# Value block copied by ScalarE and summed by a selection matrix, batch 0's keys and values made during the expert scatter, experts' first weights loaded by tile for 23 tiles

## What was changed

In the first attention the copy of the value block goes from VectorE to ScalarE, one unit earlier; the four transposes of 128 columns become matmuls with a matrix of ones and zeros that picks and sums the four partial blocks (16 columns each), and VectorE's reduction goes away. In the experts' block W1 is no longer held whole: SyncE loads a tile's W1 into its buffer once the hidden matmuls of two tiles before are done, and there are 23 tiles, eleven pairs and one. Context rows, keys and values of batch 0 are made in the experts' block, behind the routing; the tokens are counted behind the third of those jobs. In the cross-attention the gathered results are added batch by batch, batch 0 first, the rest between the copies of the queries; sums over the feed-forward's weights move into the loop of batch 0.

```diff
-        ... VALUES, COPY_VALUES, TURN_OUT, GATHER = ... 16, 16, 18, 18
+        ... VALUES, COPY_VALUES, TURN_OUT, GATHER = ... 16, 15, 18, 18
@@ first attention: TensorE, ScalarE, VectorE
-                        mm = pe.transpose(value_ps[:, q * P:(q + 1) * P], value_part[:, q * P:(q + 1) * P], ident[:, :])
+                        mm = pe.matmul(value_ps[:, q * DH:(q + 1) * DH], value_part[:, q * P:(q + 1) * P], gather_cols[:, :], start=True, stop=True)
...
+                def copy_values(b, w):
+                    act.wait_ge(S["values"], b * HEADS + w // TOK_TILES + 1)
+                    act.copy(value_part[:, :], value_ps[:, :]).then_inc(S["value_copied"], 1)
...
+                dve.tensor_reduce(gather_cols[:, :], ident[:, :].rearrange("p (g d) -> p d g", g=4)[:, 0:DH, :], AX.X, ALU.add).then_inc(S["sel_ready"], 1)
...
-                    dve.tensor_copy(value_part[:, :], value_ps[:, :]).then_inc(S["value_copied"], 1)
...
-                    dve.tensor_reduce(o_sum[:, :, :], value_ps[:, :].rearrange("p (q g d) -> p q d g", q=TOK_TILES, g=4)[:, :, 0:DH, :],
-                                      AX.X, ALU.add).then_inc(S["gathered"], 1)
...
-                    own.done(dve.tensor_tensor(o_heads[:, h, :, :], o_sum[:, :, :],
-                                               row_inv[:, h, 0, :]. ... , ALU.mult))
+                    dve.tensor_tensor(o_heads[:, h, :, :], value_ps[:, 0:TOK_TILES * DH].rearrange("p (q d) -> p q d", d=DH),
+                                      row_inv[:, h, 0, :]. ... , ALU.mult).then_inc(S["gathered"], 1)
@@ experts: sizes and jobs
-SLOT_TILES = 24
+SLOT_TILES = (ALL_TILES * P - 1) // P + EXPERTS
+PAIR_TURNS = SLOT_TILES // 2
+        KV_JOBS = [("ctx", 0), ("ctx", 1)] + [("k", f) for f in range(PAIRS)] + [("v", f) for f in range(8)]
+        COUNT_AFTER, ROOT_AFTER, N_BEFORE_ROOT = 3, 5, 10
@@ experts: SyncE
-                for e in range(EXPERTS):
-                    sp.dma_start(w1_all[:, e * DK:(e + 1) * DK, :], ...).then_inc(S["all_w1_in"], 16)
+                def load_w1(r, e):
+                    sp.dma_start(w1[:, r, :]..., A["L0_ffn_W1"][bass.ds(e, 1)]...).then_inc(S[f"w1_ready{r}"], 16)
...
+                    for r in range(2):
+                        sp.wait_ge(S[f"h_mm{r}"], i + 1)
+                        load_w1(r, following[r])
@@ experts: TensorE, behind the router's logits
+                for n in range(len(KV_JOBS)):
+                    if n == COUNT_AFTER:
+                        count_tokens()
+                    keys_and_values(n)
+                pe.wait_ge(S["kv_copied"], len(KV_JOBS))
...
+                expert_last = load_owner(slice(SLOT_TILES - 1, SLOT_TILES))
+                hidden(PAIR_TURNS, 0)
+                down(PAIR_TURNS, 0, expert_last)
@@ experts: VectorE
-                    dve.tensor_copy(w1[:, r, :], w1_all[:, bass.ds(e * DK, DK), :]...).then_inc(S[f"w1_ready{r}"], 1)
@@ cross-attention: TensorE, VectorE
-                for j in EARLY:
+                for j in LATENT:
                     job(0, True, j)
...
+                do(add_experts(0))
+                moments_of(TILES_0)
+                second_variance(1, TILES_0)
+                both_scales(2, TILES_0)
+                ready_lat(0, True)
...
+                REST_AFTER = {JOB_AT["q", 0]: 0, JOB_AT["q", 1]: 1, JOB_AT["q", 3]: 2, JOB_AT["q", 4]: 3, JOB_AT["q", 5]: 4, JOB_AT["q", 7]: 5}
...
                         copy_job(b, j)
+                        if first and j in REST_AFTER:
+                            rest_of_tokens(REST_AFTER[j])
```

More of the change, by code:

```diff
@@ L470, in body @@
                         exps(b, u)
+                    if (s := stage(u, COPY_VALUES, first, tail)) and s[1] == 0:
+                        copy_values(b, s[2])
                     if u % UNITS == OUT_ROOT and not first and (tail or not u >= UNITS):
@@ L617, in body @@
                 def body(b, u, first, last, tail):
-                    mixed, sums, copied, out = (stage(u, lag, first, tail) for lag in (COMBINE, COEF, COPY_VALUES, GATHER))
-                    copied = copied if copied and copied[1] == 0 else None
+                    mixed, sums, out = (stage(u, lag, first, tail) for lag in (COMBINE, COEF, GATHER))
                     sums = sums if sums and sums[1] == 0 else None
@@ L673, in _ @@
                 dve.wait_ge(S["x_added"], BATCH * 2)
[L676 removed]
+DVE_A = HEADS + 1 + 1 + 2
+HD = 64
+INNER = HEADS * HD
+PAIRS = HEADS // 2
 EXPERTS = 8
@@ L792, in _ @@
                 sorted_x = x_slots_d.rearrange("(i r p) d -> i r p d", r=2, p=P)
+                sp.wait_ge(S["logit_mm"], 1)
+                sp.wait_ge(S["owner_ready"], 1)
+                for r in range(2):
+                    load_w1(r, load_owner(slice(r, r + 1)))
+                sp.wait_ge(S["stats_ready"], 3)
+                for e in range(W2_AHEAD, EXPERTS):
+                    load_w2(e)
                 sp.wait_ge(S["scattered"], 16 * ALL_TILES)
@@ L795, in _ @@
                     sp.dma_start(x_slots[:, r, :], sorted_x[0, r]).then_inc(S[f"xs_in{r}"], 16)
[L796 to L799, removed]
+                with sp.Fori(0, PAIR_TURNS) as i:
+                    following = [load_owner(bass.ds(2 * i + 2 + r, 1)) for r in range(2)]
                     for r in range(2):
@@ L803, in _ @@
                         sp.dma_start(x_slots[:, r, :], sorted_x[bass.ds(i + 1, 1), r].rearrange("a p d -> p (a d)")).then_inc(S[f"xs_in{r}"], 16)
+                    for r in range(2):
+                        sp.wait_ge(S[f"h_mm{r}"], i + 1)
+                        load_w1(r, following[r])
+                for r in range(2):
+                    sp.wait_ge(S[f"w1_ready{r}"], 16 * (PAIR_TURNS + 1))
             @block.gpsimd
@@ L855, in _, with count_tokens @@
                 pe.transpose(psum[7][:, 0:EXPERTS * FF_TILES], b1_rows[:, :], ident[0:EXPERTS * FF_TILES, 0:EXPERTS * FF_TILES]).then_inc(S["b1_turned"], 1)
[L856 to L859, removed]
+                def count_tokens():
+                    pe.wait_ge(S["masks_ready"], 1)
+                    pe.wait_ge(S["onehot_ready"], 1)
+                    pe.matmul(psum[5][:, 0:NTILE * EB], ones_b[:, :], onehot_b[:, :, :].rearrange("p t e -> p (t e)"), start=True, stop=True).then_inc(S["count_mm"], 1)
+                    pe.matmul(psum[6][:, 0:NTILE * EB], before[:, :], onehot_b[:, :, :].rearrange("p t e -> p (t e)"), start=True, stop=True).then_inc(S["count_mm"], 1)
@@ new lines, in keys_and_values @@
+                def keys_and_values(n):
+                    kind, f = KV_JOBS[n]
+                    to = psum[n % 4]
+                    if n < 4:
+                        pe.wait_ge(S["xnT_ready"], BATCH * DK)
+                    done = max(n - 3, {"ctx": 0, "k": 2, "v": 2}[kind])
+                    if done > 0:
+                        pe.wait_ge(S["kv_copied"], done)
+                    if n == 0:
+                        pe.wait_ge(S["rows_ready"], 1)
+                    if n == 2:
+                        pe.wait_ge(S["wkv_in"], 16)
+                    if kind == "ctx":
+                        for q in range(TOK_TILES):
+                            mm = pe.transpose(to[:, q * P:(q + 1) * P], rows[:, q, f * P:(f + 1) * P], ident[:, :])
+                    elif kind == "k":
+                        for k in range(DK):
+                            mm = pe.matmul(to[:, :], wkv[:, k, f * P:(f + 1) * P], rowsT[:, k, :], start=k == 0, stop=k == DK - 1)
+                    else:
+                        t, half = f // 2, f % 2
+                        for k in range(DK):
+                            mm = pe.matmul(to[:, :], rowsT[:, k, t * P:(t + 1) * P], wkv[:, k, INNER + half * 512:INNER + (half + 1) * 512],
+                                           start=k == 0, stop=k == DK - 1)
+                    mm.then_inc(S["kv_mm"], 1)
@@ L869, in _ @@
                 turn(1, 16)
[L870 to L893, removed]
@@ new lines, in hidden @@
+                def hidden(i, r):
+                    pe.wait_ge(S["xsT_ready"], 2 * i + r + 1)
+                    pe.wait_ge(S[f"w1_ready{r}"], i * 16 + 16)
+                    for f in range(FF_TILES):
+                        for k in range(DK):
+                            mm = pe.matmul(psum[2 + 2 * r + f // 4][:, (f % 4) * P:(f % 4 + 1) * P], w1[:, r, k * FF + f * P:k * FF + (f + 1) * P],
+                                           x_slotsT[:, r, k, :], start=k == 0, stop=k == DK - 1)
+                    mm.then_inc(S[f"h_mm{r}"], 1)
@@ new lines, in down @@
+                def down(i, r, e):
+                    pe.wait_ge(S["relu_act"], 2 * i + r + 1)
+                    pe.wait_ge(S["relu_dve"], 2 * i + r + 1)
+                    pe.wait_ge(S["all_w2_in"], 16 * EXPERTS)
+                    for f in range(FF_TILES):
+                        mm = pe.matmul(psum[6 + r][:, 0:DIM], hiddenT[:, r, f, :], flat(w2_all[:, bass.ds(e * FF_TILES + f, 1), :]),
```

(126 more changed lines are left out.)

199 lines of the change are left out of this document (95 added, 104 removed).

## The computation

```python
# layer 0: differential attention, 16 heads of 16, two maps per head, a mask per head
s1, s2 = q1 @ k1.T * 0.25 + mask, q2 @ k2.T * 0.25 + mask
o = (softmax(s1) - lam * softmax(s2)) @ v
x = x + (rms_norm(o) * rms_scale * 0.2) @ W_o
# layer 0: mixture of 8 experts, each token goes to its best one
probs = softmax(layernorm(x) @ router_W + router_b); e = argmax(probs)
x = x + probs[e] * (relu(layernorm(x) @ W1[e] + b1[e]) @ W2[e] + b2[e])
# layer 1: cross-attention, 16 heads of 64
q, (k, v) = layernorm(layernorm(x)) @ Wq, layernorm(ctx) @ Wkv
x = x + softmax(clip(q @ k.T / 8, -11, 11)) @ v @ Wo + bo
# layer 1: feed-forward with ternary weights, 8-bit tokens, a convolution of 3 taps and silu
x = x + ffn(layernorm(x))
```

## Baseline

| | before |
|---|---|
| time, median of 3 | 1629.19 us |
| the profiled execution, its own time | 1627.39 us |
| its span in the trace | 1625.6 us |
| busy: PE, DVE, ACT, POOL | 1297.0, 1189.5, 870.6, 361.2 us |
| mean granted TensorE clock | 0.906 |
| expert hidden matmuls (L878) and down matmuls (L887), all 24 tiles | 89.7 and 84.9 us, 7.3 us a tile |
| TensorE's wait for the first scattered tile (L865), longest | 31.8 us |
| loads of 1024 KB, median to landing: a_mask, experts' weights b_w_all | 5.3 and 15.6 us |
| first scores of the cross-attention (L1319) | at 1008.56 us |

### One profiled run, no edit

How to read it: one execution, slowest core, us unless ns; L and a number is a source line. 1 busy time by engine, 2 the same in 40 slices (tenths; PEclk the granted TensorE clock), 3 DMA queues, 4 the chain that set the end, 5 groups by cost and what they waited for, 6 DMA issues and landing times. The chain is left out here.

```text
span 1625.6 us, 21215 instructions
## 1 busy us (share of the span) xinstructions
PE 1297.0 (80%) x6125; PEld 715.0 (44%) x6126; DVE 1189.5 (73%) x2673; ACT 870.6 (54%) x1848; POOL 361.2 (22%) x230
## 2 busy tenths in 40 slices
PE   3788788877778777653999958999899999999552
PEld 1344345434444443353999923236224522632331
DVE  3999999999999999653333334682887578477676
ACT  2889888888888889410111213543455256235321
POOL 2211300120012000004000040850571076037200
PEclk8989978997999899856999979999999999999775
DMA  7666743474347433096011160020011001001100
GB/s 207 181 185 184 211 126 131 143 198 120 135 143 200 124 107 127 1 339 225 32 39 35 32 219 22 0 53 13 0 27 27 26 0 30 23 14 27 27 13 14
DMA packets 102788, 152.83 MB, mean 94 GB/s; under 512 B 8736, under 2 KB 64240, under 8 KB 101296
## 3 DMA queue, kind: packets, MB, share of 16 engines
q1 hardware_dynamic: 97264, 144.01, 29.8%
q0 software_dynamic: 1984, 4.72, 1.0%
q10 hardware_dynamic: 3456, 3.15, 0.6%
HBM read 115.80 MB, written 10.88 MB: 78 GB/s over the span
## 5 line engine op out<-in xcount | busy, mean ns | idle before, releaser
L454 ACT ACTIVATE a_prob<-a_prob,a_neg_max 128x512 f32<-128x512 f32 x512 | 366.8, 719 | 55.6 <-DVE a_neg_max L558 48.6
L558 DVE CUSTOM_DVE_ANT_0 a_prob<-a_bank,a_mask 128x512 f32<-128x512 f32 x512 | 338.3, 681 | 5.3 <-PE a_bank L350 5.3
L350 PE MATMUL a_bank<-a_k_packed,a_q_packed 96*128 96x512 bf16 x512 | 195.1, 417 | 126.6 <-DVE a_neg_max L558 112.2
L576 DVE SCALAR_TENSOR_TENSOR a_attn<-a_prob,a_coef 128x512 f32<-128x512 f32 x256 | 203.9, 797 | 5.1 <-PE a_bank L350 2.7
L1587 ACT ACTIVATE c_prob<-c_prob 128x1024 f32<-128x1024 f32 x128 | 134.7, 1056 | 121.7 <-DVE c_prob L1686 121.0
L1686 DVE TENSOR_SCALAR c_prob<-c_scores 128x1024 f32<-128x1024 f32 x128 | 153.4, 1212 | 54.6 <-PE c_scores L1319 53.1
L359 PE MATMUL a_bank<-ident,a_attn 128*128 128x128 f32 x1024 | 172.4, 295 | 7.8 <-ACT a_attnT L462 7.8
L359 PEld LDWEIGHTS a_bank<-ident,a_attn 128*128 128x128 f32 x1024 | 131.0, 151 | 98.6 <-issue 44.5
L350 PEld LDWEIGHTS a_bank<-a_k_packed,a_q_packed 96*128 96x128 bf16 x512 | 51.7, 101 | 239.3 <-DVE a_neg_max L558 210.7
L1269 POOL TENSOR_TENSOR c_key_sum<-c_key_sum,c_prob 128x1024 f32<-128x1024 f32 x64 | 151.9, 2374 | 8.8 <-POOL c_key_sum L1269 4.0
L462 ACT COPY a_attnT<-a_bank 128x512 f32<-128x512 f32 x256 | 145.5, 569 | 12.1 <-PE a_bank L359 12.0
(11 more groups left out here) (254 smaller groups left out, 1888.1 us busy)
## 6 DMA issues: line engine op xcount, KB each, us to landing
a_mask<-in_mask_Bx16xSxS_ff_dram SPq DMA_DIRECT2D x64, 1024.0 KB, 5.3
b_w_all<-in_L_ffn_W_dram SPq DMA_DIRECT2D x16, 1024.0 KB, 15.6
a_k_packed<-a_part SPq DMA_DIRECT2D x96, 128.0 KB, 4.3
a_q_packed<-a_part SPq DMA_DIRECT2D x96, 128.0 KB, 5.4
c_recip_b<-c_recip_d SPq DMA_DIRECT2D x16, 512.0 KB, 5.7
x_sorted<-zeros SPq DMA_DIRECT2D x26, 128.0 KB, 5.5
b_x_slots<-x_sorted SPq DMA_DIRECT2D x26, 128.0 KB, 2.0
b_y_sorted<-b_y_slots ACTq DMA_DIRECT2D x24, 128.0 KB, 1.7
```

The lines of the kernel that those rows point to most:

```text
L350: pe.matmul(score_ps[n % 4][:, :], q_packed[:, hm, q * P:(q + 1) * P], k_packed[:, hm, :], start=True, stop=True).then_inc(S["scores"], 1)
L454: act.activation(tile, tile, ACT.Exp, bias=neg_max[:, h % 2, q, m:m + 1], scale=-1.0, accum_out=row_sum[:, h % 2, m, q:q + 1]).then_inc(S[ ...
L558: dve.tensor_tensor_reduce(prob[:, h % 2, q, m, :], score_ps[(u * MAPS + m) % 4][:, :], mask[:, h % 2, q, :], -1.0, 3.0e38, ALU.add, ALU.m ...
L576: dve.scalar_tensor_tensor(out=attn[:, h % 2, q, :], in0=prob[:, h % 2, q, 1, :], scalar=coef[:, h % 2, q:q + 1], in1=prob[:, h % 2, q, 0, ...
```

## On the chip

The edit saved 3.5% of the run time.

The kernel takes 1571.53 us, the median of 4 runs (1566.1 to 1577.03), against 1628.7 us before (median of 4, one run more than in the table further up; 1626.7 to 1629.3). The ratio is 0.9651, with a 95% interval of 0.9611 to 0.9691: 57 us, or 3.5%, faster. The profiled execution took 1577.03 us, its span in the trace is 1575.2 us, the granted clock 0.91 on average. That execution is the slowest of the four, 5.5 us above their median, so a table made from its trace accounts for less than the 57 us.

What follows compares the result with a forecast made beforehand. VectorE was taken to pace the first attention, a serial chain of waits the cross-attention's start. Terms 28 + 3 + 24 = 55 us off 1629 gave 1574 us, range 1550 to 1600.

Steps and rivals of the forecast that it cites:

- 28 us in the first attention: First attention: VectorE loses about 1.0 us a head, ScalarE gains a copy; 4.5% of some 640 us, 28 us.
- 3 us in the experts' block: Experts' block: one tile of 24 goes, 7.3 us of TensorE, less unoverlapped odd tile and token-count wait; net 3 us.
- 24 us at the start of the cross-attention: Cross-attention's start: keys and values leave, four gathers instead of sixteen; first scores fall from 1008.56 to about 984 us.
- the keys and values cost nothing where they went: Scatter in the experts' block: TensorE is idle there for 31.8 us, nearly long enough for the keys and values.
- the forecast 3 to 4 us: Experts' block: counting the tokens waits behind three key jobs, costing some 3 to 4 us.
- ScalarE would become nearly as full as VectorE was: First attention: ScalarE gains about 37 us of copies, going from 174.63 to 186 of 200 us; at best 7% less time.
- the allowance: First attention: two engines close to full wait on each other, so 4.5% less time instead of at best 7%.
- The rival: Experts' block: first weights take 15.6 us a tile instead of 5.3, 90 us more, ending near 1664 us; slower 0.03.

Runs made afterwards that it cites:

- the attention's part alone: The kernel before with only the first attention of the kernel after, other two blocks unchanged: 1613.03 us against 1627.06 us, ratio 0.9913.
- the rest alone: The kernel after with the first attention of the kernel before: 1598.85 us, ratio 0.9836 to the kernel before.
- the repeated whole change: The whole change unaltered, run again on the same chip beside the kernel with the loop written out: 1570.54 us, ratio 0.9645 to the kernel before.

## Review

### Why the prediction was right

The time forecast was 1574 us, and the kernel takes 1571.5 us. The forecast named three gains, 28 us in the first attention, 3 us in the experts' block and 24 us at the start of the cross-attention. In the traces they are 17.8, 7.0 and 29.1 us, and 3.5 us come back after the first scores: together 50.4 us of span. So the total was right partly by luck: two errors cancelled, as the attention was sized too large and the rest too small. The other 6.8 us of the 57 are that the execution in the trace was 5.5 us above its median and the one before 1.3 us below.

**The main cause is the start of the cross-attention.** From the first gather to the first scores it took 67.2 us before and 38.1 us after. With everything changed except the first attention the kernel was 28.2 us faster than before, and this stage was as short (37.9 us). When all sixteen gathered tiles were again added before batch 0's latents, the stage took 49.7 us. So 17.5 us come from making batch 0's keys and values elsewhere, and 11.6 us from waiting for four gathers instead of sixteen. The second gain needs the first: before, the sixteen gathers and additions were done by 964.9 us, while the values' matmuls ran until 984.6 us, so adding batch 0 alone would have freed nothing there (argued from the trace; no run has it alone). The forecast had the mechanism and put 24 us on it. It took the first scores to fall to 984 us on the old clock; from the same first gather they would now stand at 941.4 + 38.1 = 979.5 us.

**That the keys and values cost nothing where they went was nearly right.** TensorE waited 31.8 us for the scattered tiles before; now it works 15.14 of 20 us there (720 to 740 us), and the stage from first scatter to first hidden matmul is 1.3 us shorter, not longer. The price was the token count behind three of those jobs (two for the context rows and one for keys, not three for keys as the forecast has it): from logits to first scatter 14.5 us instead of 10.9, which is the forecast 3 to 4 us.

**The experts' block gained 7.0 us and not 3, but the other 4 us came with the attention's part.** The forecast was 7.3 us for one tile fewer, less the overlap that the odd tile lacks and the wait of the token count. With everything changed except the first attention, the stretch from the first operation of the experts' block to the first gather took 246.0 us instead of 248.9: 2.9 us, as forecast. One tile fewer is worth 6.2 us there in the whole change (175.2 us for the tiles instead of 181.4). With the attention's part alone, the experts unchanged, the same stretch was 3.8 us shorter, and 3.1 us of that is the router: its matmuls ran partly at the higher of TensorE's two clock levels (0.59 granted instead of 0.50), and the stage took 26.0 us instead of 29.1. In the kernel with the attention's loop written out they ran at 0.50 and the stage took 29.1 us again, so that gain hangs on what goes before it and is no steady part of the change. The tiles owe nothing to the clock: before and after the change their first hidden matmuls ran at 0.50, for about 4 us. The Trainium skill, "TensorE: Matmul & The Clock Gate", section "What's actually happening", says that the low clock is the default and that activity lifts it. The traces agree in the scatter, with 0.50 where TensorE was idle before and 0.81 to 0.96 where it now has the key and value matmuls; the router's matmuls before do not fit as simply, as they kept TensorE busy for 18.76 of 20 us at 0.50.

**The attention is the term that was mis-sized: 28 us forecast, 13 to 18 us seen.** The forecast allowed for two full engines waiting on each other, "4.5% of some 640 us", and nothing for a stall that the change itself brings; that is the step that failed. The stall came at the loop's end, where TensorE's taken branch lasted 7.48 us (6.64 to 7.48 us in the four profiles with the loop and the copy on ScalarE) instead of 0.24; VectorE and ScalarE then waited up to 4.3 and 5.2 us. The two batches outside the loop became 5.8 and 11.9 us shorter, the two inside it 0.1 and 2.8 us. With the loop written out the kernel was 6.0 us faster in the median, and in the profiled executions the attention ended 16 to 18 us earlier, 34 us before the old one: there the four batches were 4.3 to 6.7% shorter, so the allowance itself was about right, or low. So the branch is shown to be a large part of what was missing.

**Who paces the attention.** The forecast said that ScalarE would become nearly as full as VectorE was. In the steady 200 us from 400 us on they are busy 189.63 and 191.10 us. With the copy left on VectorE and only the reduction removed, the kernel took 1618.3 us, 5.3 us more than with the copy on ScalarE (1613.0 us; both with experts and cross-attention as before). That difference is small because the copy on ScalarE brings the stall along: outside the loop the reduction gave 2.1 and 3.5 us a batch and the copy another 2.6 and 7.7 us, and inside the loop the stall took the copy's gain back. No run has the copy on VectorE and the loop written out, so the copy's worth over all four batches is not measured.

**The rival did not come about.** The forecast's way to a slower kernel was first weights that take 15.6 us a tile to land and hold up the pairs of tiles. They land after 4.8 us (median of 24 transfers of 1024 KB), not after 15.6, and no wait of TensorE for them stands in the trace.

**What stays open.** The attention's part alone gave 14.0 us and the rest alone 28.2, 42.2 in sum, while the whole change gave 55 to 57. In the traces the parts do add up to the first scores of the cross-attention: these came 18.2 us earlier with the attention's part alone, 33.2 us with the rest alone, 51.4 in sum, and 53.9 and 52.0 us with the whole change. Behind them the execution with the attention's part alone lost 9.4 us (626.4 us to the end instead of 617.0) in work that this kernel does as before, 9.1 of them in its second batch. Why, the trace does not say; and as its ten runs spread over 24 us, one execution does not settle the medians.

### What to carry to other kernels

Look first for the serial stretch in which each engine waits in turn: moving batch 0's keys and values into another stretch's idle time and starting after the first quarter of the gathers was worth 29 us, and taking 1.0 us a head off the engine that was 99% busy 13 to 18 us (34 us where no stall stood in the way). When the pacing engine is relieved, its load is not the bound any more but the next engine's, and a new stall can take back much of the gain; look in the trace for the first hole in steady work. And compare two versions only where nothing else differs: the 5 us between the copy on VectorE and the copy on ScalarE look like the worth of moving it, but a stall that only one of the two had lies in them.

### What the runs showed of the hardware that was not expected

A taken loop branch of TensorE lasted 0.23 to 0.24 us in three profiles (the kernel before, the rest alone, the copy left on VectorE) and 6.64, 6.88, 6.91 and 7.48 us in four others whose attention has the copy on ScalarE. With the attention's part alone (6.91 us) and with the copy left on VectorE there (0.23 us) TensorE's own instructions are the same. This row is of the repeated whole change:

```profile
L190 PEldq COMPARE_BRANCH  x2: 83/3480/6876, 334.3 to 498.1; - x2
```

The Trainium skill, "Runtime: NRT & Kernel Launch", section "Instruction fetch mechanics", says that a taken branch to a page outside the fetch window waits for a transfer of that page. The traces agree for the long branches: in each of the four, two transfers of 16 KB of instructions on one queue (q8) start 2.3 to 3.1 us after the branch begins, and in the three short ones none on that queue runs during the branch. That TensorE waits for just these transfers is inferred from the times, and why the same branch needs none in the other kernels no run settles. The instruction queues of the whole change from 333.2 to 340.7 us, during the branch (packets, MB, share of the DMA engines):

```profile
q8 instruction: 2, 0.03, 3.6%
q14 instruction: 2, 0.02, 0.7%
```

The load on the DMA engines alone does not tell them apart: their share was 0.84 in the 4.7 us up to the short branch in the kernel before, and 0.81 in the 4.2 us up to the long one.

A float32 matmul with 16 moving columns (263 ns in the median) was hardly shorter than the transpose of 128 columns that it replaced (273 ns), and the trace has two of them for each matmul of the program, 512 instead of 256 over the attention. The selection matrix relieved VectorE, but not TensorE: from 300 to 460 us these matmuls took 16.0 us instead of the transposes' 10.1, and TensorE's busy time in the 200 us from 400 us on rose from 161.35 to 172.93 us, partly because the stretch now holds more of the work.
